# A four-block hybrid layer: the first attention's front one turn ahead, its stacks built by transfers, products and norms on GpSimd

**Profiler page.** One profiled execution on the slowest core, in us unless ns is written; L12 is line 12 of the kernel. 1 busy time (PEld: TensorE's weight loads), 2 busy tenths in 40 slices (PEclk: granted clock), 3 DMA queues, 4 the chain that ended last, 5 costly groups with the idle time before them and its releaser, 6 DMA issues.

```text
span 3846.4 us, 77111 instructions
## 1 busy us (share of the span) xinstructions
PE 3537.6 (92%) x31031; PEld 2575.3 (67%) x31351; DVE 2926.3 (76%) x6320; ACT 1846.6 (48%) x3244; POOL 639.0 (17%) x1032
## 2 busy tenths in 40 slices
PE   2799999999999999999999999999999999999998
PEld 1477666677666677666677666677666677666666
DVE  3577778777777777778777778777778777778776
ACT  1344555444555444545444555444555444555443
POOL 0111111111111111121111111111121111121110
PEclk9899999999999999999999999999999999999999
DMA  2110111110111110111110111110111110111110
GB/s 58 27 28 21 37 37 34 29 29 21 37 37 33 30 29 21 37 37 30 33 29 21 37 37 31 33 29 21 37 37 29 34 29 21 37 37 30 33 28 20
DMA packets 137887, 120.53 MB, mean 31 GB/s; under 512 B 18209, under 2 KB 136737, under 8 KB 137537
## 3 DMA queue, kind: packets, MB, share of 16 engines
q1 hardware_dynamic: 137536, 115.61, 11.7%
HBM read 9.65 MB, written 4.19 MB: 4 GB/s over the span
## 4 chain that ended last, share of the span: by engine, by line
PE 77%; DVE 9%; DMA 4%; ACT 4%; issue 2%; POOL 2%; SPq 1%; DVEq 0%; POOLq 0%; ACTq 0%
PE sk L563 20%; PE by_dve L580 9%; PE sq L547 8%; PE sq L550 5%; PE by_dve L615 5%; PE sk L566 4%; DMA k1T<-shift_b 3%; PE by_act L652 3%; PE by_dve L628 3%; PE by_act L597 2%; PE by_dve L629 2%; ACT kTa L905 2%; PE by_dve L635 2%; PE by_act L622 2%; PE by_act L782 2%
## 5 line engine op out<-in xcount | busy, mean ns | idle before, releaser
L925 ACT ACTIVATE probs<-sk 128x512 f32<-128x512 f32 x1152 | 684.7, 597 | 826.4 <-PE sk L566 683.3
L1118 DVE RECIPROCAL rb<-by_dve 128x256 f32<-128x256 f32 x256 | 449.1, 1754 | 199.2 <-PE by_dve L580 199.2
L1089 DVE TENSOR_REDUCE negs_b<-sq 128x2 f32<-128x512 f32 (+1 forms) x768 | 514.3, 686 | 58.2 <-PE sq L550 53.3
L1398 POOL TENSOR_TENSOR full<-full 128x512 f32<-128x512 f32 x256 | 325.2, 1271 | 873.0 <-DVE full L1176 873.0
L1369 POOL TENSOR_TENSOR rstd<-var,minus_half 128x2 f32<-128x2 f32 (+1 forms) x161 | 122.9, 763 | 1839.4 <-DVE var L1077 1565.9
L563 PE MATMUL sk<-qT,kwT 128*128 128x128 f32 (+1 forms) x2048 | 397.1, 331 | 3.0 <-DMA qT<-shift_b 2.8
L563 PE MATMUL sk<-qT,k1T 128*128 128x128 f32 (+1 forms) x2048 | 398.3, 329 | 0.4 <-DMA qT<-shift_b 0.4
L550 PE MATMUL sq<-mask_q,ident_h 128*128 128x256 bf16 (+1 forms) x1152 | 365.5, 317 | 0.0
L566 PE MATMUL sk<-mask_k,ident_h 128*128 128x256 bf16 (+1 forms) x1152 | 356.6, 310 | 0.0
L563 PEld LDWEIGHTS sk<-qT,kwT 128*128 128x128 f32 x2048 | 307.8, 191 | 53.5 <-issue 12.7
L1089 DVE TENSOR_REDUCE negs_a<-sq 128x2 f32<-128x512 f32 (+1 forms) x384 | 252.3, 687 | 100.3 <-PE sq L550 95.9
(11 more groups left out here) (226 smaller groups left out, 6834.4 us busy)
## 6 DMA issues: line engine op xcount, KB each, us to landing
qT<-full SPq DMA_DIRECT2D x256, 128.0 KB, 3.0
k1T<-shift_b SPq DMA_DIRECT2D x128, 256.0 KB, 4.7
kwT<-full SPq DMA_DIRECT2D x256, 128.0 KB, 3.0
x<-L_attn_a_x SPq DMA_DIRECT2D x32, 128.0 KB, 2.1
out<-y SPq DMA_DIRECT2D x32, 128.0 KB, 1.8
qT<-shift_b SPq DMA_DIRECT2D x64, 16.0 KB, 2.1
wwink<-c_w_wink SPq DMA_DIRECT2D x1, 768.0 KB, 5.0
wlora<-c_w_dq SPq DMA_DIRECT2D x1, 576.0 KB, 5.2
```

Source lines behind the costliest of these rows:

```text
L925: act.activation(probs[:, slot_of_probs(use["t"], g), t, :], sk[n % 2][:, :], ACT.Exp, scale=use["scale"]).then_inc(s["probs"], 1)
L1089: dve.tensor_reduce(dst[:, int(m % PIECES > 0), first + hs[0]:first + hs[-1] + 1], sq[n % 2][:, :].rearrange("p (j w) -> p j w", w=w), AX_ ...
L1118: then(dve.reciprocal(rd, b[:, T:2 * T]))
L1398: pool.tensor_tensor(products[:, :, 0, :], products[:, :, 0, :], products[:, :, 1, :], ALU.add)\
```

**Old kernel.**

- median of 3 runs: 3847.59 us (3842.85 to 3852.12)
- the profiled execution, its own time: 3848.26 us
- span of the profiled execution: 3846.4 us
- PE busy: 3537.6 us (92%), 31031 matmul records
- DVE busy: 2926.3 us (76%)
- ACT busy: 1846.6 us (48%)
- POOL busy: 639.0 us (17%)
- mean granted TensorE clock: 0.982 of full speed
- chain that ended last: PE 77%, DVE 9%, DMA 4%, ACT 4%, issue 2%, POOL 2%

**Reference program.**

```python
# 32 sequences of T = 256 tokens, C = 128; every block adds to x
x = x + attn_a(layernorm(x))   # 16 heads of 8, causal, softmax, projection, biases
x = x + ffn(layernorm(x))      # silu(x Wg^T) * (x Wu^T), Wd; integer weights / 127
x = x + attn_b(layernorm(x))   # 16 heads of 96 (32 plain + 64 rotated), values of 32
x = x + ffn(layernorm(x))      # the same weights again
# attn_b: q, k1, v1 through low rank with rms norms; kw, vw, ks, vs straight from x
# ks, vs: only of the 32 tokens with the highest x @ w_imp, in order of position
a1 = _attn(q, k1, v1, causal=True)
a2 = _attn(q, ks, vs, causal=False)
a3 = _attn(q, kw, vw, causal=True)
out = g[:, 0] * a1 + g[:, 1] * a2 + g[:, 2] * a3   # g: a softmax of three numbers per sequence
return out @ w_proj
```

**Modification.**

- The first attention's norm, projections, stacks, maxima and shifts of sequence i are done in turn i, the rest of that attention in turn i + 1; all later blocks are a turn later than before, so four sequences are in flight, and there are 35 turns instead of 34, the first and the last three partial.
- Queries and keys of the first attention are projected already turned (features on the partitions, ordered by place in the head, through weights laid out on the host). ScalarE and VectorE split them into three bf16 parts, and 12 transfers a turn bring the parts to their rows of the stacks. `A_split` and `A_turn` are gone. The shifts reach the stacks by a transfer too (2 rows with ones in the keys, in place of 32 rows).
- The attention products and the sums of the second attention's branches are steps of their own (`B_pv`, `B_sm`). ScalarE copies the products out, scaled by the gate, VectorE inverts the sums, GpSimd multiplies and adds. GpSimd also applies the norms and weighs the probabilities of the 32 kept tokens.
- The host turns the weights. Constants are loaded in two groups, by two issuing engines, and what only later blocks need is prepared ahead of turn 1.
- The list of steps has a new order.

```diff
-TURNS = NSEQ + 2
+TURNS = NSEQ + 3
...
-    B_krope A_norm B_qn:0 B_out B_q:0 F1_norm B_krT A_xT B_v:0 B_vw:0 A_qkv:0 B_q:1 B_kn:0 A_split:0 A_qkv:1
-    B_max1:0 A_split:1 F1_xT A_turn:0 B_max1:1 F1_h:0 A_turn:1 B_v:1 B_max1:2 B_rank F1_h:1 A_turn:2 A_turn:3
...
+    B_vw:0 B_v:0 B_krope B_qn:0 A_norm B_q:0 B_krT B_out B_kn:0 F1_norm B_q:1 B_v:1 B_rank A_t:0 B_w:0 F1_xT
+    A_t:1 B_qn:1 B_vw:1 F1_h:0 B_max1:0 A_t:2 A_t:3 B_kn:1 B_max1:1 A_t:4 B_pos B_q:2 F1_h:1 B_max1:2 B_wn:0
+    B_q:3 B_max1:3 B_sel F1_h:2 B_wn:1 B_max1:4 B_max1:5 B_gate F1_out B_max1:6 B_max1:7 B_ks A_t:5 B_max1:8
+    B_max1:9 A_t:6 B_w:1 A_t:7 A_t:8 B_max1:10 B_max1:11 A_pv:0 A_t:9 A_xT B_m1 B_max3:0 B_soft B_max3:1 A_t:10
+    B_vs B_ksT A_t:11 B_max3:2 B_w:2 B_t1:0 B_max3:3 B_max3:4 B_t1:1 B_t1:2 B_w:3 B_max3:5 B_pv1:0 A_pv:1 B_t1:3
+    B_sm1:0 B_t1:4 B_t1:5 A_o B_max3:6 B_pv1:1 B_max3:7 A_yT B_t1:6 A_out F0_norm B_max3:8 B_t1:7 B_t1:8 B_sm1:1
+    B_max3:9 B_keep B_t1:9 B_pv1:2 B_s2T:0 F0_xT B_sm1:2 B_max3:10 B_s2T:1 B_max3:11 F0_h:0 F0_h:1 B_t1:10
+    F0_h:2 B_t1:11 B_m3 B_s2:0 F0_out B_n2:0 B_norm A_qk B_pv1:3 A_v B_t3:0 B_t3:1 B_t3:2 B_s2:1 B_t3:3 B_sm1:3
+    B_t3:4 B_n2:1 B_pv3:0 B_t3:5 B_sm3:0 B_t3:6 A_max:0 A_max:1 B_pv3:1 A_max:2 B_sm3:1 B_t3:7 A_max:3 A_max:4
+    B_t3:8 A_max:5 A_max:6 B_pv3:2 A_max:7 A_max:8 A_x B_xT B_sm3:2 B_small A_max:9 B_p2:0 B_p2:1 B_t3:9 B_t3:10
+    B_rms B_imp A_max:10 B_pv2:0 B_t3:11 A_max:11 B_nT B_pv2:1 B_pv3:3 A_m B_sm3:3
...
+AHEAD_BY_ONE = ("A_norm", "A_x", "A_xT", "A_qk", "A_v", "A_max", "A_m")
+ONLY_AHEAD = [step for step in ORDER if step[0] in AHEAD_BY_ONE]
+NO_AHEAD = [step for step in ORDER if step not in ONLY_AHEAD]
...
+        self.order, self.before = ONLY_NEWEST, ONLY_AHEAD
...
+        thirds = sb("thirds", [P, 3, 2, T], BF16)
...
+        STACKED = [((0, 1, 2), (0, 3, 5)), ((3, 4), (1, 4)), ((5,), (2,))]
...
+                def stack(_):
+                    for third, (q_parts, k_parts) in enumerate(STACKED):
+                        sp.wait_ge(*at(i, "split", third + 1))
+                        for stacks, of, parts in ((qTa, 0, q_parts), (kTa, 1, k_parts)):
+                            for part in parts:
+                                sp.dma_start(stacks[DA * part:DA * (part + 1), :, :], thirds[:, third, of, :])\
+                                    .then_inc(s["stacked"], 16)
+                def a_m(_):
+                    sp.wait_ge(*at(i, *emptied("A_m")))
+                    sp.dma_start(qTa[SA:SA + 2, :, :], shift_a[SA:SA + 2 * H, :]).then_inc(s["shift_set"], 16)
+                part_of = dict(A_x=a_x, F1_out=f1_out, A_m=a_m, A_qk=stack, B_q=lambda g: heads_in("B_q", g, qT, "q_in"),
...
-            for n, (name, integer, dst, k) in enumerate(TURNED):
-                pe.wait_ge(s["c_loaded"], 16 * (len(LOADED) + n + 1))
...
+            pe.wait_ge(s["first_loaded"], 16 * len(FIRST))
+            pe.wait_ge(s["set_dve"], 1)
...
+                def pv(name, g, use, sums=False):
                     pe.wait_ge(*at(i, "probs", done("probs", use["t"], PIECES * g + 2)))
                     b = fill(name, g)
                     pr = probs[:, slot_of_probs(use["t"], g), :, :]
-                    for sums in (False, True):
-                        for tb in range(TB):
...
+                    for tb in range(TB):
+                        for j in range(G):
+                            weights = pr[:, 0, j * P:(j + 1) * P] if tb else \
+                                pr[:, 1 + j // 2, (j % 2) * T:(j % 2 + 1) * T]
+                            stationary = ones[:, 0:VD] if sums else use["v"][:, tb, G * g + j, :]
+                            mm = pe.matmul(b[VD * j:VD * (j + 1), tb * P:T], stationary, weights,
+                                           start=(tb == 0), stop=(tb == 1), skip_group_check=True)
                     filled(mm)
...
-                def a_qkv(tb):
-                    b = fill("A_qkv", tb, needs=emptied("A_xT"))
...
+                def a_qk(_):
+                    b = fill("A_qk", needs=emptied("A_xT"))
+                    for of in range(2):
+                        mm = pe.matmul(b[:, of * T:(of + 1) * T], wqkv[:, of * C:(of + 1) * C], xnT_a[:, :], start=True, stop=True)
+                    filled(mm)
+                def a_v(_):
+                    b = fill("A_v", needs=emptied("A_xT"))
+                    for tb in range(TB):
+                        mm = pe.matmul(b[:, tb * C:(tb + 1) * C], xnT_a[:, tb * P:(tb + 1) * P], wqkv[:, 2 * C:3 * C],
+                                       start=True, stop=True)
                     filled(mm)
                 def a_max(g):
                     if g == 0:
-                        taken("A_turn", 7)
+                        pe.wait_ge(*at(i, "stacked", 32 * PARTS))
...
+                def a_qk(_):
+                    act.wait_ge(*at(i, *was_filled("A_qk")))
+                    b = bank_of("A_qk")
+                    for of in range(2):
+                        ins = act.activation(thirds[:, 0, of, :], b[:, of * T:(of + 1) * T], ACT.Identity, bias=bqk[:, of:of + 1])
+                    ins.then_inc(s["split"], 1)
+                    for of in range(2):
+                        ins = act.activation(qk[:, of, :], b[:, of * T:(of + 1) * T], ACT.Identity, bias=bqk[:, of:of + 1])
+                    ins.then_inc(s["act_used"], 1)
+                def values_scaled(name, g, branch):
+                    n = walk.among((name, g), ("B_pv1", "B_pv3"))
+                    if n == 0:
+                        act.wait_ge(*at(i, "gates", 1))
+                    act.wait_ge(*at(i, "summed", max(0, n - 1)))
+                    act.wait_ge(*at(i, *was_filled(name, g)))
+                    act.activation(unscaled[:, n % 2, :], bank_of(name, g)[:, 0:T], ACT.Copy, scale=gate[:, branch:branch + 1])\
+                        .then_inc(s["act_used"], 1)
...
+            def prepare_rest():
+                for rows in (k1T, kwT, qT):
+                    ins = dve.memset(rows[SB:P, :, :], 0.0)
+                ins.then_inc(s["set_dve"], 1)
+                dve.wait_ge(s["set_dve"], 2)
+                dve.memset(wkv_all[0:QL, :, :, :], 0.0)
+                for data in (x3, negs_b, osum, x2_old):
+                    dve.memset(data[:, :, :], 0.0)
+                dve.wait_ge(s["set_pool"], 1)
+                dve.wait_ge(s["rest_loaded"], 16 * len(REST))
+                for n, (_, dst) in enumerate(INTEGER):
+                    dve.tensor_scalar(dst[:, :], w_int[n], FFN_SCALE, None, ALU.mult)
+                dve.tensor_scalar(wq[:, :, :, :], wq[:, :, :, :], gcol[0:QL, 0:1], None, ALU.mult)
+                dve.tensor_scalar(wkv[:, :, :, :], wkv[:, :, :, :], gcol[QL:P, 0:1], None, ALU.mult)
+                dve.tensor_scalar(wsmall[:, KR:GT], wsmall[:, KR:GT], 1.0 / H, None, ALU.mult)
+                for keys in (k1T, kwT):
+                    dve.memset(keys[SB:SB + 1, :, :], 1.0)
+                dve.tensor_scalar(wimp_all[:, :], wimp_all[:, :], wimp[:, 0:1], None, ALU.mult).then_inc(s["set_dve"], 1)
+                dve.wait_ge(s["set_dve"], 3)
...
-                def norm(name, x, dst):
+                def norm(name, x):
...
-                    dve.wait_ge(*at(i, "rstd", done("rstd", name)))
-                    for tb in range(TB):
...
-                    written("A_m")
-                    dve.tensor_copy(qTa[rows, :, :], shift_a[rows, :].unsqueeze(1).broadcast_to((2 * H, H, T)))\
-                        .then_inc(s["shift_set"], 1)
...
-                def normalise(name, g, branch):
-
-                    rd = rb[:, walk.among((name, g), ("B_pv1", "B_pv3")) % 2, :]
+                def invert(name, g):
+                    n = walk.among((name, g), SUMS)
+                    dve.wait_ge(*at(i, "summed", max(0, n - 1)))
                     b = full_bank(name, g)
-                    then(dve.reciprocal(rd, b[:, T:2 * T]))
-                    if branch == 0:
...
+                    empties(dve.reciprocal(rb[:, n % 2, :], b[:, 0:T]))
...
-                    norm("A_norm", x0, xn)
-
...
+                    norm("A_norm", x0)
+                def a_qk(_):
+                    written("A_qk")
+                    then(dve.tensor_tensor(qk[:, :, :], qk[:, :, :], thirds[:, 0, :, :], ALU.subtract))
+                    dve.tensor_copy(thirds[:, 1, :, :], qk[:, :, :]).then_inc(s["split"], 1)
+                    dve.wait_ge(*at(i, "split", 2))
+                    dve.tensor_tensor(thirds[:, 2, :, :], qk[:, :, :], thirds[:, 1, :, :], ALU.subtract).then_inc(s["split"], 1)
+                def a_v(_):
+                    b = full_bank("A_v")
+                    for tb in range(TB):
+                        v_of = va[:, tb, 0:VA * H].rearrange("p (h d) -> p h d", h=H)[:, :, VA // 2:VA // 2 + DA]
+                        ins = dve.tensor_tensor(v_of, b[:, tb * C:(tb + 1) * C].rearrange("p (h d) -> p h d", h=H),
```

(160 more changed lines are left out.)

178 lines of the change are left out of this document (43 added, 135 removed).

**Estimate beforehand.** The prediction took TensorE to bound the kernel and summed 3848 - 202 (transposes) - 71 (waits) - 10 (start and extra turn) = 3565 us, range 3470 to 3690, with chances of 0.90 faster, 0.03 within 0.2% and 0.07 slower.

**After the run.** Faster: a run takes 3.8% less time than it did.

| | before | after |
|---|---|---|
| median | 3845.41 us (3842.85 to 3852.12, 4 runs) | 3703.7 us (3675.93 to 3719.69, 4 runs) |
| ratio of the two | | 0.9621 (0.9562 to 0.9681) |
| the profiled execution, its own time | 3848.26 us | 3675.93 us |
| its span, mean granted clock | 3846.4 us, 0.982 | 3673.8 us, 0.960 |

The change made the kernel 142 us faster, half of the 283 us that were forecast. The executions of the changed kernel lie 44 us apart (those of before 9 us), and the shortest has the highest clock and the longest the lowest: 0.960 at 3675.93 us, 0.946 at 3719.69 us. The clock has two levels, full and half, so twice the missing share of the span is time at half clock: 294 us against 401 us. Those 107 us more would cost 54 us by this estimate, so the clock is enough to explain the spread.

What follows compares the result with a forecast made beforehand.

Steps and rivals of the forecast that it cites:

- TensorE bounds the kernel: From 1000 to 2800 us TensorE is busy 1707.0 of 1800 us, so only columns or waits taken from it pay.
- GpSimd has room for its new work: On GpSimd: half-sized products, norms and the rest add about 15 us a turn to 20, which fits.
- The transposes of the stacks: On TensorE: these transposes go for certain, 6.3 us a turn, 202 us in 32 turns.
- taking products and sums apart: On TensorE: products and sums are only taken apart, so nothing is added to its work.
- The old waits: TensorE's waits for spread keys, summed branches and last stack, 142 us in all; half counted as gained, 71 us.
- The transfers that build the stacks: The 12 transfers and GpSimd's longer links bring waits of their own, set against the old waits, leaving 71 us gained.
- the way to slower: Transfers landing after the first score step wants them: 10 us a turn would give about 3880 us; slower had chance 0.07.
- The queue's issues in three rounds: One queue issues the 12 transfers in three rounds, each waiting for a split; named in the strongest way to slower.
- The start and the end: 20 us without matmul at the start come back in part, the extra partial turn costs a bare chain; 10 us gained.

**Why the prediction had the right direction and the wrong size.**

The change took 142 us off and not 283 because the 12 small transfers that now build the first attention's stacks of queries and keys drain too slowly. TensorE stood still for them 3.6 us in nearly every turn and then worked for some microseconds at half clock. With the same bytes written to 16 rows a transfer in place of 8 the kernel took 3490 us instead of 3704.

**TensorE bounds the kernel, and GpSimd has room for its new work: right.** VectorE's busy time fell from 2926 to 2538 us and GpSimd's rose from 639 to 1076 us, 13.7 us a turn where 15 were forecast, and of TensorE's waits for either none is above 11.0 us from 1000 to 2800 us.

**The transposes of the stacks, 6.3 us a turn or 202 us in 32 turns: gone, but worth less.** With the stacks' wait removed too (16 rows a transfer), TensorE is busy 102.9 us a turn from 1000 to 2800 us instead of 109.5. Of these 6.6 us, 1.9 are the clock's: the kernel before has 58 us at half clock in that stretch, 3.7 us a turn, and the other has none. So the work itself fell by 4.8 us a turn. Where the other 1.5 us went is not traced; the forecast added nothing for taking products and sums apart, and that was not tried by itself.

**The old waits, of which half of 142 us was counted: too careful by itself.** The waits for spread keys, summed branches and the last stack fell from 66.5 us to 2.2 us in that stretch. With the stacks' transfers out of the way, TensorE stands idle 1.8 us a turn instead of 6.0, and the half clock between 250 and 3450 us, 89 us before, falls to 3 us. The kernel with 16 rows a transfer took 3490 us, 355 us under the kernel before, where the forecast had 283 us. It puts the rows in an order that gives other scores, and the one with half of the transfers leaves parts of the queries and keys out. So the two show what the wait cost, and no kernel that computes this layer was measured at that time. The best that does took 3583 us, with the first score steps moved about 4 us later.

**The transfers that build the stacks: the step that failed.** The prediction set the new waits against the old ones in one term, 71 us gained, and named late transfers only as the way to slower, at 10 us a turn. Measured, TensorE's idle time hardly fell, from 6.0 to 5.5 us a turn, and the half clock grew, from 89 to 167 us between 250 and 3450 us; so nothing came of that term. The prediction never timed the transfers against the work that stands between projection and first score step, 13 us in the trace after. The 12 transfers of 64 KB need 17 us from the start of the projection to the last landing, of which 7.2 us pass between the first and the last issue and 8.15 us from there to the landing, because transfers to 8 rows run at 62 GB/s. That is the main cause of the missing half of the gain, 6.7 us a turn, and it costs twice:

- the wait itself, 3.6 us each time in the steady turns. With TensorE kept busy in it by 8 products of no use, which leaves the wait's length and takes its effect on the clock away, the kernel took 3613 us; with the transfers aimed at 16 rows, 3490 us: 123 us apart. The traces agree: the wait is 135.0 us over the span of the changed kernel's profiled execution and 20.6 us, in the first turns, with 16 rows;
- the clock behind it. After standing still for 4 us TensorE worked at 1.2 GHz for 3.4 to 10.2 us. Keeping it busy brought the changed kernel from 3704 to 3613 us, 90 us.

Together 214 us, from 3703.7 to 3489.9 us. Nearly the same 3489.0 us came out when half of the transfers were left out. No term of the sum stood for the clock at all, though the trace of before has 89 us at half clock in its middle, in 26 pieces of 3.4 us, about one a turn. Why the transfers to 8 rows are slow is only in part known. The packets counted fit 8 engines for each against 16, but each packet also took 83 ns against 25.

**The queue's issues in three rounds, which the prediction named as what would make the transfers late: not the limit.** They were late, but with 16 rows a transfer the same queue issued the same number at the same pace, they landed 2.7 to 2.8 us after their issue, and the wait was gone from the steady turns.

**The start and the end, 10 us gained: about right.** The first product with the second attention's small weights came 6.8 us earlier, and the last one was followed by 120.0 us instead of 128.7, 15.5 us in all. The second group of constants does cost its part: TensorE waits 28.2 us once for the last of what VectorE prepares from it, and from 40 to 80 us it is busy 10.6 us while VectorE is busy 30.7 us.

```profile
PE sk L576 <- DVE wimp_all L1073: 28.2, 1, 28.2
```

**What to carry to other kernels.**

When a transfer takes the place of work on TensorE, time the whole path from the last producer to the first reader against the work that stands between them, and look at how many rows one transfer writes: here 16 rows instead of 8 took the time from the last issue to its landing from 8.2 to 2.8 us. A wait of 3.6 us a turn on a busy TensorE cost about three quarters as much again in the clock behind it (90 us beside 123), so a sum by waits alone is too small both for waits that go and for waits that come. Moving the reader about 4 us later covered the transfers (3583 us instead of 3704), but the half clock stayed, as it seems because seven score steps then stood in a row.

**What the runs showed of the hardware that was not expected.**

- A 64 KB transfer to 8 rows left 8 packets under 512 B and drained at 62 GB/s; to 16 rows it left 16 and ran at 98 GB/s, the pace at which the queue issued.
- Eight matmuls a turn whose result nobody reads made the kernel 90 us faster (3704 to 3613 us) and narrowed its executions from 44 to 2 us.
- With no such wait left, TensorE held 2.4 GHz nearly throughout: 3 us at the half clock in 3200, where the kernel before had 89.
- The half clock also came without a long standstill: in the kernel before, whose longest wait of TensorE from 1000 to 2800 us was 2.1 us, and with seven score steps in a row, where TensorE had stood idle for 0.25 us at most.
